# Third layer of a four-layer graph kernel: exponentials of cosines of one half spilled and transposed for the other half

## The edit

A cosine block (i, j) is the transpose of block (j, i), and tanh and exponential act on each element alone. With eight tiles to a group (a chunk is as wide as eight tiles), tile t now takes its chunks in the order t//8, ..., 3, 0, ..., t//8 - 1. Chunks at and behind its own group are computed as before ("fresh", 80 of 128); those strictly behind are also stored to DRAM, in pieces of 128 floats, from one of four exponential buffers (48 stores of 0.5 MB). Chunks ahead of its group ("turned", 48) are loaded from there (128 rows of 4 KB), transposed on TensorE into the same pairs of banks, and multiplied by VectorE straight from PSUM. The loop of the tiles on TensorE, ScalarE and SyncE is written out. The weighted sum adds in the new order of chunks.

```diff
...
                 w2, b2b = sb("w2", [P, D], c=cl), sb("bias2", [P, D], c=cl)
                 blk = [sb(f"blk2_{i}", [P, N], c=cl) for i in range(RING)]
                 tnh = [sb(f"tnh{i}", [P, CH], c=cl) for i in range(2)]
-                expd = [sb(f"expd2_{i}", [P, CH], c=cl) for i in range(2)]
+                KEPT_E, TURNED_E = 4, 4
+                expd = [sb(f"expd2_{i}", [P, CH], c=cl) for i in range(KEPT_E)]
+                mirror = [sb(f"mirror{i}", [P, CH], c=cl) for i in range(TURNED_E)]
+                cos_dram = nc.dram_tensor("cos_spill", [N, N], F32).ap()
                 wgt = [sb(f"wgt2_{i}", [P, CH], c=cl) for i in range(2)]
                 rec = sb("rec", [P, 1], c=cl)
                 coef, teff = sb("coef", [P, NT], c=cl), sb("teff", [P, 1], c=cl)
...
                         link(nc.vector.scalar_tensor_tensor(out=y, in0=tmp, scalar=1.5, in1=y, op0=ALU.add,
                                                             op1=ALU.mult))
-                def cos_tiles(eng, body):
-                    for t in range(RING):
-                        body(t, t, False)
-                    with eng.Fori(1, NT // RING - 1) as r:
-                        for u in range(RING):
-                            body(r * RING + u, u, False)
-                    for u in range(RING):
-                        body(NT - RING + u, u, u == RING - 1)
+                chunk_of = [c for t in range(NT) for c in list(range(t // TPC, NCH)) + list(range(t // TPC))]
+                fresh = [n for n in range(NT * Q) if chunk_of[n] >= n // Q // TPC]
+                turned = [n for n in range(NT * Q) if chunk_of[n] < n // Q // TPC]
+                fresh_at = {n: f for f, n in enumerate(fresh)}
+                turned_at = {n: m for m, n in enumerate(turned)}
+                stores = collections.Counter()
+                stored = {}
+                for f, n in enumerate(fresh):
+                    if chunk_of[n] > n // Q // TPC:
+                        stores[f % KEPT_E] += 16
+                    stored[f] = stores[f % KEPT_E]
+                s_st_e = [sem(f"cos_exp_stored{i}") for i in range(KEPT_E)]
+                s_mir = [sem(f"cos_mirror_in{i}") for i in range(TURNED_E)]
+                s_mt = sem("cos_mirror_turned")
                 with nc.Block() as block:
                     @block.sync
...
                         sp.dma_start(w2[:, :], t_in["W2T"]).then_inc(s_w, 16)
                         sp.dma_start(b2b[:, :], t_in["bias2"].broadcast_to([P, D])).then_inc(s_w, 16)
-                        def load(t, u, last):
-                            if not (isinstance(t, int) and t < RING):
+                        def load(t):
+                            if t >= RING:
                                 sp.wait_ge(s_b, (t - RING + 1) * Q)
                             elif t == 0:
                                 sp.wait_ge(s_et, GROUPS)
                             elif t in (1, 2):
                                 sp.wait_ge(s_oe if t == 2 else node.s_o, GROUPS)
-                            sp.dma_start(blk[u][:, :], adjT[t]).then_inc(s_blk[u], 16)
-                        cos_tiles(sp, load)
+                            sp.dma_start(blk[t % RING][:, :], adjT[t]).then_inc(s_blk[t % RING], 16)
+                        def store_exp(n):
+                            f, t, c = fresh_at[n], n // Q, chunk_of[n]
+                            sp.wait_ge(s_r, f + 1)
+                            sp.dma_start(cos_dram[c * CH:(c + 1) * CH, t * P:(t + 1) * P].rearrange("(k p) i -> p k i", p=P),
+                                         expd[f % KEPT_E][:, :].rearrange("p (k i) -> p k i", i=P))\
+                                .then_inc(s_st_e[f % KEPT_E], 16)
+                        def load_mirror(n):
+                            m, t, c = turned_at[n], n // Q, chunk_of[n]
+                            if m >= TURNED_E:
+                                sp.wait_ge(s_mt, m - TURNED_E + 1)
+                            sp.dma_start(mirror[m % TURNED_E][:, :], cos_dram[t * P:(t + 1) * P, c * CH:(c + 1) * CH])\
+                                .then_inc(s_mir[m % TURNED_E], 16)
+                        for t in range(RING):
+                            load(t)
+                        for t in range(NT):
+                            for n in range(t * Q, t * Q + Q):
+                                if n in fresh_at and chunk_of[n] > t // TPC:
+                                    store_exp(n)
+                            if t + 1 < NT:
+                                if (t + 1) % TPC == 0:
+                                    last_fresh = max(f for f, n in enumerate(fresh) if n < (t + 1) * Q)
+                                    for f in range(last_fresh - KEPT_E + 1, last_fresh + 1):
+                                        sp.wait_ge(s_st_e[f % KEPT_E], stored[f])
+                                for n in range((t + 1) * Q, (t + 2) * Q):
+                                    if n in turned_at:
+                                        load_mirror(n)
+                            if t + RING < NT:
+                                load(t + RING)
                         def columns(t, u, r):
                             if isinstance(t, int):
...
                         turn_back(GROUPS - 1)
                         weight_unit(GROUPS - LAG - 1)
-                        def cosines(t, u, q):
-                            wait_from(pe, s_t, t * Q + q - 1)
+                        def cosines(n):
+                            if n >= 2:
+                                if n - 2 in fresh_at:
+                                    pe.wait_ge(s_t, fresh_at[n - 2] + 1)
+                                else:
+                                    pe.wait_ge(s_b, n - 1)
+                            t, c = n // Q, chunk_of[n]
+                            if n in turned_at:
+                                m = turned_at[n]
+                                pe.wait_ge(s_mir[m % TURNED_E], 16 * (m // TURNED_E + 1))
+                                for k in range(TPC):
+                                    last = nc.tensor.transpose(ps[:, 2 * (n % 2) + k // 4, (k % 4) * P:(k % 4 + 1) * P],
+                                                               mirror[m % TURNED_E][:, k * P:(k + 1) * P], ident[:, :])
+                                last.then_inc(s_mt, 1)
+                                return
                             for k in range(TPC):
-                                j = q * TPC + k
-                                last = nc.tensor.matmul(ps[:, 2 * (q % 2) + k // 4, (k % 4) * P:(k % 4 + 1) * P],
-                                                        xhT[:, j * P:(j + 1) * P], xhT[:, bass.ts(t, P)],
+                                j = c * TPC + k
+                                last = nc.tensor.matmul(ps[:, 2 * (n % 2) + k // 4, (k % 4) * P:(k % 4 + 1) * P],
+                                                        xhT[:, j * P:(j + 1) * P], xhT[:, t * P:(t + 1) * P],
                                                         start=True, stop=True)
                             last.then_inc(s_x, 1)
-                        def weighted_sum(t, u, q):
-                            pe.wait_ge(s_b, t * Q + q + 1)
-                            if q == 0:
-                                wait_from(pe, s_res, t - 1)
+                        def weighted_sum(n):
+                            pe.wait_ge(s_b, n + 1)
+                            t, c = n // Q, chunk_of[n]
+                            if n % Q == 0 and t >= 2:
+                                pe.wait_ge(s_res, t - 1)
                             for k in range(TPC):
-                                j = q * TPC + k
-                                last = nc.tensor.matmul(ps[:, 4 + u % 2, 0:XW], wgt[q % 2][:, k * P:(k + 1) * P],
-                                                        xw[:, j * XW:(j + 1) * XW], start=(j == 0), stop=(j == NT - 1))
+                                j = c * TPC + k
+                                last = nc.tensor.matmul(ps[:, 4 + t % 2, 0:XW], wgt[n % 2][:, k * P:(k + 1) * P],
+                                                        xw[:, j * XW:(j + 1) * XW], start=(n % Q == 0 and k == 0),
+                                                        stop=(n % Q == Q - 1 and k == TPC - 1))
                             last.then_inc(s_num, 1)
                         pe.wait_ge(node.s_v, GROUPS)
                         pe.wait_ge(node.s_tz, GROUPS)
...
                             turn_unit(q)
                             weight_unit(q)
                             if q >= GROUPS - 2:
-                                cosines(0, 0, q - GROUPS + 2)
+                                cosines(q - GROUPS + 2)
                         pe.wait_ge(s_ones, 1)
                         pe.wait_ge(s_xwe, GROUPS)
-                        def body(t, u, last):
-                            for q in range(Q):
-                                if q + 2 < Q:
```

(63 more changed lines are left out.)

## The computation

```python
def _L2_gnn_ref(x, A_shape, W, bias, b):
    y = jnp.linalg.norm(x, axis=-1, keepdims=True)
    A = x @ x.T / (y @ y.T)
    A = A * b
    A = jnp.tanh(A / 8.0) * 8.0
    A = jnp.exp(A) * A_shape
    A = A / jnp.sum(A, axis=-1, keepdims=True)
    x = A @ x
    return x @ W.T + bias
...
x = _layernorm(x + _L0_gnn_ref(x, adj, L0_gnn_W, L0_gnn_b), axis=-1)
x = _layernorm(x + _L1_gnn_ref(x, adj, adj, ...), axis=-1)
x = _layernorm(x + _L2_gnn_ref(x, adj, L2_gnn_W, L2_gnn_bias, L2_gnn_b), axis=-1)   # x is 4096x128
x = _layernorm(x + _L3_gnn_ref(x, L3_gnn_evals, adj, L3_gnn_t), axis=-1)
```

## The kernel as it stood

| what | value |
|---|---|
| median of 3 runs | 2699.37 us (2698.94 to 2703.59) |
| profiled execution | 2705.17 us, span 2703.3 us |
| TensorE matmul / weight load busy | 2510.9 us (93%) / 2296.9 us (85%) |
| VectorE / ScalarE / GpSimd busy | 1608.5 / 1300.5 / 742.0 us |
| cosine products start | from 1768.5 to 2236.9 us of the span |
| stretch 1900 to 2000 us | TensorE busy 100.00 us, VectorE 46.51, ScalarE 55.88, granted clock 1.00, DMA share 0.38, 138 GB/s |
| last products of the fourth layer, 2485 to 2703 us | TensorE busy 212.73 of 218 us, DMA share 0.74 |

### One profiled run, no edit

The page is one execution under the profiler, slowest core; times in us unless marked ns, Lnnn a source line. Parts: engine busy times, 40 slices in busy tenths (PEclk is TensorE's granted clock), DMA queues, the critical chain, the costliest instruction groups (busy, mean ns, idle before and its releaser), DMA issues. The chain is left out here.

```text
span 2703.3 us, 53077 instructions
## 1 busy us (share of the span) xinstructions
PE 2510.9 (93%) x21837; PEld 2296.9 (85%) x21837; DVE 1608.5 (60%) x2395; ACT 1300.5 (48%) x1437; POOL 742.0 (27%) x920
## 2 busy tenths in 40 slices
PE   4899979999579999999999997789999999999999
PEld 4789969998279999999999996489999995447999
DVE  5884423335679999999999983834444441002343
ACT  4763130002668888888888873445555551000000
POOL 1553000003165665656656530720000000000000
PEclk8999979999889999999999998989999999999999
DMA  9685547767324344343343422333434437887885
GB/s 372 226 338 191 198 193 260 268 253 273 133 108 180 126 159 156 127 176 138 147 169 127 169 85 78 109 148 145 155 128 152 149 131 271 303 304 282 310 297 192
DMA packets 58386, 522.09 MB, mean 193 GB/s; under 512 B 8321, under 2 KB 18081, under 8 KB 27937
## 3 DMA queue, kind: packets, MB, share of 16 engines
q1 hardware_dynamic: 53664, 518.47, 51.6%
q10 hardware_dynamic: 4608, 2.10, 0.3%
HBM read 509.91 MB, written 10.63 MB: 193 GB/s over the span
## 5 line engine op out<-in xcount | busy, mean ns | idle before, releaser
L1231 PE MATMUL banks<-hW,region 128*128 128x128 f32 x6144 | 771.2, 279 | 0.0
L1231 PEld LDWEIGHTS banks<-hW,region 128*128 128x128 f32 x6144 | 718.8, 192 | 0.0
L886 POOL TENSOR_SCALAR row<-row 128x1024 f32<-128x1024 f32 x128 | 358.6, 2810 | 508.8 <-DMA row<-in_adj_dram 503.3
L1178 DVE SCALAR_TENSOR_TENSOR region<-banks,region 128x1024 f32<-128x1024 f32 x384 | 452.6, 1217 | 25.4 <-ACT banks L1271 22.9
L1271 ACT ACTIVATE banks<-banks 128x1024 f32<-128x1024 f32 x384 | 382.6, 1009 | 128.3 <-PE banks L1221 126.9
L854 DVE CUSTOM_DVE_ANT_0 region<-row,ebc 128x4096 f32<-128x4096 f32 x96 | 425.5, 4433 | 2.9 <-DMA ebc<-e_spill 2.9
L864 ACT ACTIVATE region<-region,stats 128x4096 f32<-128x4096 f32 x96 | 355.7, 3705 | 0.0
L1935 DVE TENSOR_TENSOR wgt<-expd,blk 128x1024 f32<-128x1024 f32 x128 | 156.8, 1225 | 253.5 <-ACT expd L1814 228.6
L1221 PE MATMUL banks<-mrow,prow 128*128 128x128 bf16 x3072 | 235.2, 220 | 45.9 <-DVE region L1178 44.4
L1663 PE MATMUL banks<-xw_ones,wgt 128*128 128x129 f32 x2048 | 257.2, 278 | 2.8 <-DVE wgt L1935 2.8
L1652 PE MATMUL banks<-xhT 128*128 (+1 forms) x2048 | 251.2, 276 | 0.5 <-ACT tnh L1801 0.5
(11 more groups left out here) (265 smaller groups left out, 2539.1 us busy)
## 6 DMA issues: line engine op xcount, KB each, us to landing
blk<-in_adjT_blk_dram SPq DMA_DIRECT2D x64, 2048.0 KB, 7.9
region<-in_adjT_blk_dram SPq DMA_DIRECT2D x58, 2048.0 KB, 8.0
row<-in_adj_dram SPq DMA_DIRECT2D x32, 2048.0 KB, 9.4
blk<-in_adj_dram SPq DMA_DIRECT2D x32, 2048.0 KB, 7.8
ebc<-in_adjT_blk_dram SPq DMA_DIRECT2D x27, 2048.0 KB, 8.0
row<-in_adjT_blk_dram SPq DMA_DIRECT2D x7, 2048.0 KB, 9.3
hW<-in_adjT_blk_dram SPq DMA_DIRECT2D x3, 2048.0 KB, 13.7
ebc<-e_spill SPq DMA_DIRECT2D x3, 2048.0 KB, 13.6
```

The lines of the kernel that those rows point to most:

```text
L886: nc.gpsimd.tensor_scalar(piece, piece, 0.0, None, ALU.is_equal).then_inc(s_mask, 1)
L1178: nc.vector.scalar_tensor_tensor(out=wgt[q % WGT][:, :], in0=ps[:, 2 * (q % BANKS):2 * (q % BANKS) + 2, :] .rearrange("p a c -> p (a c)"), ...
L1231: last = nc.tensor.matmul(ps[:, 6 + u, h * D:(h + 1) * D], wgt[q % WGT][:, k * P:(k + 1) * P], hW[:, (j * HEADS + h) * D:(j * HEADS + h + ...
```

## Expected

The prediction took TensorE to bound the third layer. From 2699.4 us it took 40 us off for transposes replacing products in 48 chunks and added 3 us for waits, giving 2662 us, range 2651 to 2688 us.

## On the chip

The edit saved 1.2% of the run time.

The changed kernel takes 2670.07 us (median of 4, 2667.47 to 2671.92) beside 2700.98 us for the kernel before (median of 4). The ratio is 0.9884, with a 95% interval of 0.9867 to 0.9901, which is 26.7 to 35.9 us less. The profiled execution spans 2670.0 us instead of 2703.3 us.

What follows compares the result with a forecast made beforehand.

Steps and rivals of the forecast that it cites:

- What bounds the stage: Third layer: TensorE sets the pace; its cosine groups waited only 0.5 us in all 128 chunks.
- ScalarE's saved work is worth nothing: Third layer: the tanh and exponential skipped in 48 of 128 chunks bring no time.
- 3.68 us for a chunk: TensorE, third layer: 1.79 us of cosine products and 1.89 us of weighted sum, taken as back to back.
- ScalarE idle for more than half of the time: Third layer: ScalarE and VectorE both stand idle for more than half of a chunk's 3.68 us.
- The worth of a transpose: TensorE, 48 mirrored chunks: eight transposes take 0.98 us instead of 1.79 to 1.84 us, saving 39 to 41 us.
- the term of 3 us for waits on late mirrors: Loads of stored blocks from DRAM: the fit is narrow, so 3 us is taken off the gain for waits.
- the fit narrow: Last eight tiles: 3.5 MB loaded per tile; first mirror stands behind an 8.1 us block, wanted about 12 us after it.
- strongest way to slower: Mirrors land late in 24 tiles: 2.5 us a tile, 60 us lost against 40 gained, 2719 us; slower has chance 0.09.
- the 12.1 us of the prediction: Last eight tiles: a tile takes about 12.1 us and must load 3.5 MB.
- VectorE's slack in turned chunks: VectorE's multiply, between transposes and the banks' next use, has over 1 us to spare in most chunks.
- the starting value: Time of the kernel before from which the forecast subtracts: 2699.4 us.

## Looking back

### Why the prediction came out right, and which terms in it were off

**The main cause.** The kernel got 30.9 us faster (2700.98 to 2670.07 us) because TensorE sets the pace of the cosine stage and 48 of its 128 chunks now need eight float32 transposes instead of eight float32 products. A product of 128x128 is two matmul instructions in the trace and a transpose is one; eight products take 1.79 us, eight transposes 0.88 us. With products put back in place of the transposes, and all else kept (the tanh and exponential left out, 50 MB moved), the kernel took 2698.25 us: almost all of the gain was gone.

**What bounds the stage: right.** The prediction said that TensorE does and that ScalarE's saved work is worth nothing. ScalarE's busy time in the stage fell from 259.5 to 161.4 us. With products in place of the transposes, and that fall kept, the stage was 5.4 us shorter than before and the kernel 2.9 us (2701.11 to 2698.25 us): little, though not nothing.

**Two readings that were off.** The prediction took 3.68 us for a chunk, with 1.89 us of weighted sum, as back to back. A weighted sum that waits for nothing takes 1.79 us; the difference was a wait, and with the exponential issued first the stage of the kernel before fell from 463.1 to 452.4 us. TensorE's counted idle time there was only 1.6 us, so it did not show the other 9 us. The prediction also called ScalarE idle for more than half of the time, and it was busy for 259.5 of 463.0 us, 56%. Neither reading moves its sum by more than 1 to 2 us, but the small wait in 1.89 us was the sign of the chain that the change then exposed.

**The worth of a transpose: right in kind, too small in size.** The prediction took 0.98 us for eight from the fourth layer's transposes, which start 0.122 us apart; in this stage they start 0.11 us apart. It reckoned 39 to 41 us; with the exponential issued first, and so with no waits left, the kernels with products and with transposes differ by 44.0 us in the stage. Why the fourth layer's transposes start further apart no run here asked.

**The transfers: the term of 3 us for waits on late mirrors was too large.** The prediction called the fit narrow and took its strongest way to slower from it. TensorE waited for a mirror once, 0.8 us, and the kernel with all 48 stores and 48 mirror loads left out took 2671.75 us, no less than with them. They were off the path even at a DMA share of 0.81, also in the last eight tiles, which took 11.55 us each and not the 12.1 us of the prediction.

**The step that was missing: what the shorter turn does to the chain behind it.** The prediction looked at VectorE's slack in turned chunks only, and there it was right. It did not look at a fresh chunk, one with computed cosines, when TensorE has only transposes and a weighted sum to do in the meantime. ScalarE issued the next chunk's tanh ahead of a chunk's exponential, so the exponential waited for cosines that it does not need; from their end, the next chunk's tanh (1.1 us), the exponential (1.05 us) and the multiply (1.2 us) take about 3.6 us, with their hand-overs, until the weighted sum can start. Two long turns of TensorE (1.79 + 1.79 us) cover that but for some 0.1 us or less. A weighted sum and eight transposes (1.79 + 0.88 us) do not, and about 1 us is lost once a tile in tiles 8 to 23. In the last eight tiles, with one fresh chunk each, the program already puts the exponential first, and nothing is lost. With the exponential always first the changed kernel took 2651.22 us and its stage 408.4 us instead of 427.1 us; the kernel before gained only 10.7 us in the stage by the same move. So 8.0 (18.7 - 10.7) of the 44.0 us were given back.

**The sum.** The forecast of 2662 us was 8 us too low, within its range of 2651 to 2688 us. In the stage its errors cancel, and that is luck: it reckoned 40 us for the transposes less 3 us of waits, 37 us, and the runs showed 44.0 us less 8.0 us of waits that it did not foresee (the 0.8 us for the mirror among them), 36.0 us. Most of the 8 us of the miss lie elsewhere: 1.6 us in the starting value (2699.4 instead of 2700.98 us), and 5.1 us because the kernel gained 30.9 us and not the stage's 36.0 us. The profiled executions do not settle where these went, as the start of the stage alone varied by 7.4 us over six of them. But they may be more than spread: in all four kernels with the new loop the whole kernel gained 2.5 to 6.7 us less than its stage, and in the kernel before with the exponential first it gained 0.6 us more than its stage. The cause stays open.

**The clock.** The granted clock was 1.00 over the whole stage, with 384 transposes in it. The Trainium skill, "TensorE: Matmul & The Clock Gate", Part 4, says that transpose-mode work does not count as busy for the clock gate in the way that matmuls do. By that the clock might have fallen in tiles 24 to 31, where transposes are the most frequent; here it was 1.00 from 2140 to 2198 us, within these tiles, and they took 11.55 us each, back to back. Every eight transposes stood between products that run for 1.79 us, and no run here has transposes alone, so what the page says of those was not tested. The same page of the Trainium skill, section Terms, calls the transpose mode four times faster for FP32. Here the measured factor against an ordinary float32 product is about 2 (1.79 against 0.88 us for eight).

### What to carry to other kernels

When a step on the bounding engine gets shorter, look at what that step was covering: here two turns of TensorE had covered all but some 0.1 us of a chain of 3.6 us through ScalarE and VectorE, and half a turn less exposed 1 us of it in each of 16 tiles. Where an engine runs its program in order, try the instruction whose input is ready, and whose result is wanted next, ahead of one that must wait: here that was worth 18.7 us of the changed kernel's stage and 10.7 us of the old one's; the sign of the opposite is an idle gap on an engine that is far from full, ended by an input of a later item. Transfers that are asked for a tile ahead can double the DMA share without being on the path.

### What the runs showed of the hardware that was not expected

- A float32 transpose of 128x128 costs half of a float32 product of that size: 0.11 us start to start against 0.22 us, and one instruction against two. Its weight load is shorter as well, 140 ns against 192 ns.
- Stores of 0.5 MB in pieces of 512 bytes landed in 4.0 us (median of 48), and the loads of 0.5 MB in rows of 4 KB in 6.6 us, in one queue with the 2 MB blocks.
- VectorE multiplies 128x1024 float32 out of two PSUM banks as fast as out of SBUF, 1222 and 1223 ns.
